# A macaron block of two routed layers around attention: where the routing weights of the second layer are multiplied in

### Which function is being tuned?

```python
x = L0_attn_x                                  # (16, 512, 128)
x = x + 0.5 * ffn(layernorm(x))
x = x + attention(layernorm(x))                # 16 heads of 64, rotary, causal
x = x + 0.5 * ffn(layernorm(x))                # the same weights again

def ffn(h):                                    # 32 experts of width 64, a shared one of width 128
    score = sigmoid(h @ gate_w.T)
    choice = score + bias                      # 4 groups of 8: the best 2 groups, then the top 8 experts
    w = 2.5 * picked_scores / sum(picked_scores)
    g, u = h @ expert_gate, h @ expert_up      # for every token and every expert
    return sum_e w[t, e] * ((silu(g) * u) @ expert_down[e]) + shared_mlp(h)
```

### What does the change do?

The routing weights of turn 2's pairs from 4 on and of turn 3's pairs from 8 on are transposed to rows of 32 experts, written to DRAM, and spread by DMA into SBUF tiles; VectorE multiplies them into the up product in its PSUM bank, ahead of the product with `hidden`, and these pairs have no broadcast matmul. In attention, routing of turn 2 takes other places among the head pairs on VectorE and GpSimd. In turn 0 the weighted pairs begin at step 8 and come two a step, the broadcast alternates between two banks, the second sequence's variance comes later, and the weights of two more steps are used in split form.

```diff
 DOWN_LAG = 3
-FIRST_WEIGHTED = {0: 10, 3: 5}
-CATCH_UP = 3
+FIRST_WEIGHTED = {0: 8, 3: 5}
+CATCH_UP = 2
+PE_WEIGHTED = {0: STEPS, 1: STEPS, 2: 3, 3: 7}
+W_TILES = 8
 RING = 8
...
-CHUNK_ORDER = (1, 2, 0, 3, 5, 4)
+CHUNK_ORDER = (1, 2, 0, 3, 4, 5)
 EARLY_CHUNKS = 2
-WHOLE_GATES = (0, 6, 7, 8, 9, 10, 11, 12)
+WHOLE_GATES = (0, 6, 7, 8, 9, 10)
 WHOLE_DOWNS = STEPS
...
+def by_pe(j):
+    turn, p = divmod(j, STEPS)
+    return 0 < p <= PE_WEIGHTED[turn]
+def by_dma(j):
+    return j % STEPS > PE_WEIGHTED[j // STEPS]
 def hidden_step(j):
...
     at = min(j + LAG, TURNS * STEPS - 1 - left // 2)
+    if by_dma(j):
+        n = PE_WEIGHTED[turn]
+        return max(j, turn * STEPS + n + LAG + (p - n) // CATCH_UP)
     return max(at, turn * STEPS + FIRST_WEIGHTED[turn] + (p - 1) // CATCH_UP) if turn in FIRST_WEIGHTED else at
...
+        first_by_dma = [k for k in range(TURNS * STEPS) if by_dma(k)]
+        def w_tile(k):
+            return early[first_by_dma.index(k) % W_TILES]
+        def wbc_bank(k):
+            return (wbc_ps, qk_ps)[k % 2] if k < STEPS else wbc_ps
...
         o_ps = misc_ps
-        norm_ps = (misc_ps, qk_ps, misc_ps, misc_ps, misc_ps, misc_ps)
-        var_ps_at = [qk_ps[:, 0:SUB]] * 3 + [up_ps[1][:, SPARE:SPARE + SUB], gate_ps[1][:, SPARE:SPARE + SUB],
+        norm_ps = (misc_ps, misc_ps, misc_ps, misc_ps, misc_ps, misc_ps)
+        var_ps_at = [qk_ps[:, 0:SUB], misc_ps[:, 0:SUB], qk_ps[:, 0:SUB],
+                     up_ps[1][:, SPARE:SPARE + SUB], gate_ps[1][:, SPARE:SPARE + SUB],
                                             qk_ps[:, 0:SUB]]
...
-            return k // STEPS * PAIRS + k % STEPS
+            return sum(by_pe(i) for i in range(k + 1))
...
-            if k % STEPS == 0:
+            if by_pe(k):
+                eng.wait_ge(hidden_up, routed(k))
+            else:
                 eng.wait_ge(up_used, k + 1)
-            else:
-                eng.wait_ge(hidden_up, routed(k))
...
                         sp.dma_start(inv_bc[m % 2][e * D:(e + 1) * D, :], line.broadcast_to([D, T])).then_inc(inv_in, 16)
+                def spread_weights(turn):
+                    rows = w_rows_dram[(turn - SEQS) * E:(turn - SEQS + 1) * E, :]
+                    sp.wait_ge(w_rows_up, turn - SEQS + 1)
+                    sp.dma_start(rows, w_rows[:]).then_inc(w_rows_out, 16)
+                    sp.wait_ge(w_rows_out, 16 * (turn - SEQS + 1))
+                    for k in first_by_dma:
+                        if k // STEPS == turn:
+                            i = first_by_dma.index(k)
+                            if i >= W_TILES:
+                                sp.wait_ge(up_weighted, i - W_TILES + 1)
+                            for e in range(2):
+                                row = 2 * (k % STEPS - 1) + e
+                                sp.dma_start(w_tile(k)[e * I:(e + 1) * I, :],
+                                             rows[row:row + 1, :].broadcast_to([I, T])).then_inc(w_tile_in[i % W_TILES], 16)
...
                     spread_inverse(m)
+                sp.wait_ge(s_ps, 6 * HEAD_PAIRS)
+                for turn in (SEQS, SEQS + 1):
+                    spread_weights(turn)
...
                         pe.wait_ge(x_loaded[n], 16)
+                        need(pe, logits_taken, n)
                     elif n < 4:
...
                         pe.wait_ge(centered, n + 1)
+                        pe.wait_ge(w_t_up, 1)
                     for j in range(SUB):
...
                         pe.wait_ge(consts, 16 * len(LATER))
+                        pe.wait_ge(centered, 2)
                     if r == 2:
...
                     last.then_inc(w_t_in_ps, 1)
+                    if r >= SEQS:
+                        if r == SEQS:
+                            pe.wait_ge(inv_t_up, HEAD_PAIRS)
+                        else:
+                            pe.wait_ge(var_taken, NORMS)
+                        for j in range(SUB):
+                            last = nc.tensor.transpose(qk_ps[0:E, j * P:(j + 1) * P], w_norm[:, j * E:(j + 1) * E], ident[:])
+                        last.then_inc(w_rows_ps, 1)
...
                         pe.wait_ge(w_t_up, g + 1)
-                        if g == 0:
-                            pe.wait_ge(up_used, FIRST_WEIGHTED[0])
                         if g == SEQS:
                             pe.wait_ge(e_dve, (UNITS - ON_ACT) * HEAD_PAIRS)
-                    need(pe, hidden_up, routed(k) - 1)
-                    nc.tensor.matmul(wbc_ps[:], sel_expert[:, (p - 1) * P:p * P], w_t[g % 2][:],
+                    if (g, p) == (0, 2):
+                        pe.wait_ge(up_used, FIRST_WEIGHTED[0] - 1)
+                    need(pe, hidden_up, routed(k) - (2 if k < STEPS else 1))
+                    nc.tensor.matmul(wbc_bank(k)[:], sel_expert[:, (p - 1) * P:p * P], w_t[g % 2][:],
                                      start=True, stop=True).then_inc(wbc_up, 1)
...
                     g, p = divmod(k, STEPS) if own else (None, None)
-                    weighted = [j for j in at_step(hidden_step, k, layer) if j % STEPS > 0]
+                    weighted = [j for j in at_step(hidden_step, k, layer) if by_pe(j)]
                     if own and k not in GATES_AHEAD:
...
                             center_mm(1)
-                        if p == 5:
+                        if p == FIRST_WEIGHTED[0]:
                             var_mm(1)
...
                     act.wait_ge(w_t_in_ps, r + 1)
-                    need(act, wbc_up, (r - 1) * PAIRS)
+                    need(act, wbc_up, routed((r - 1) * STEPS - 1) if r > 1 else 0)
                     copy(w_t[r % 2][:], w_t_ps(r)[:, 0:T]).then_inc(w_t_up, 1)
+                    if r >= SEQS:
+                        act.wait_ge(w_rows_ps, r - SEQS + 1)
+                        need(act, w_rows_out, 16 * (r - SEQS))
+                        copy(w_rows[:], qk_ps[0:E, :]).then_inc(w_rows_up, 1)
...
                         if p == 6:
+                            chunk_low(CHUNK_ORDER[4])
                             rstd_step(1)
                             diag_step(1)
-                            chunk_low(CHUNK_ORDER[4])
                             chunk_low(CHUNK_ORDER[5])
...
                         bring_back(2)
-                        scores_of(2)
                     if m == 14:
...
                         bring_back(1)
-                    if m == HEAD_PAIRS - 1:
                         mask_groups(2)
...
                         rotate(2 * (m + 2) + 1)
+                    if m == 12:
+                        scores_of(2)
...
                         need(dve, w_t_in_ps, r)
+                        need(dve, w_rows_ps, r - SEQS)
                         tt(norm3, raw3, inv3, ALU.mult)
...
                     h = hidden_at(j)
-                    nc.vector.tensor_mul(h[:], h[:], wbc_ps[:]).then_inc(hidden_up, 1)
+                    nc.vector.tensor_mul(h[:], h[:], wbc_bank(j)[:]).then_inc(hidden_up, 1)
...
                         maxima(0, SCORES_AT[k - 1])
-                    weighted = [j for j in at_step(hidden_step, k, layer) if j % STEPS > 0]
+                    weighted = [j for j in at_step(hidden_step, k, layer) if by_pe(j)]
                     for j in weighted[:-1]:
...
                         h = hidden_at(k)
+                        if by_dma(k):
+                            i = first_by_dma.index(k)
+                            dve.wait_ge(w_tile_in[i % W_TILES], 32 * (i // W_TILES + 1))
+                            nc.vector.tensor_mul(up_bank(k)[:], up_bank(k)[:], w_tile(k)[:]).then_inc(up_weighted, 1)
+                            dve.wait_ge(up_weighted, i + 1)
                         nc.vector.tensor_mul(h[:], h[:], up_bank(k)[:]).then_inc(up_used, 1)
...
                     if g == 0:
-                        if p == 6:
+                        if p == FIRST_WEIGHTED[0] + 1:
                             take_var(1)
...
                     inverse(m)
+                    if m == 12:
+                        routing(2, 2, 2)
+                    if m == 14:
+                        routing(2, 9, 13)
                     if more:
...
                         take_o(m - 1)
-                    if m == 14:
-                        routing(2, 3, 8)
                     if m == HEAD_PAIRS - 1:
-                        routing(2, 14, 22)
+                        routing(2, 23, 25)
                     if m + 2 < HEAD_PAIRS:
...
                         maxima(m + 1, 1)
-                    if m == HEAD_PAIRS - 1:
-                        routing(2, 23, 25)
                     if m % BURST == 0 and m > 0:
...
                         routing(2, 0, 1)
-                    if m == 12:
-                        routing(2, 2, 2)
-                    if m == 14:
-                        routing(2, 9, 13)
                     take_unit(m, 4)
...
                     take_unit(m, 5)
+                    if m == 13:
+                        routing(2, 3, 8)
+                    if m == 14:
```

(7 more changed lines are left out.)

### What did one profiled run look like?

The page is one execution under the profiler, slowest core; times in us unless marked ns, Lnnn a source line. Parts: engine busy times, 40 slices in busy tenths (PEclk is TensorE's granted clock), DMA queues, the critical chain, the costliest instruction groups (busy, mean ns, idle before and its releaser), DMA issues.

```text
span 410.8 us, 5834 instructions; the slowest of 8 cores (404.7 to 410.8 us)
## 1 busy us (share of the span) xinstructions
PE 380.4 (93%) x1797; PEld 234.5 (57%) x1797; DVE 267.3 (65%) x770; ACT 204.7 (50%) x495; POOL 177.8 (43%) x150
## 2 busy tenths in 40 slices
PE   5989899999987999999999999997949999999996
PEld 3553356666635555555555555654527567776773
DVE  0486469539867667767777467765665455887465
ACT  3372112456465656656666376562644344544442
POOL 0309300366763364444444247507300165662751
PEclk9999999999999999999999999999897999999999
DMA  7900000590000000100000000020441000000000
GB/s 212 320 34 2 0 0 2 172 340 0 2 0 0 28 27 28 26 28 3 26 27 28 26 28 26 26 86 21 128 154 28 0 2 0 1 2 26 1 2 26
DMA packets 7278, 19.35 MB, mean 47 GB/s; under 512 B 1648, under 2 KB 2416, under 8 KB 6992
## 3 DMA queue, kind: packets, MB, share of 16 engines
q1 hardware_dynamic: 6096, 15.63, 12.3%
q0 software_dynamic: 432, 3.15, 2.2%
q10 hardware_dynamic: 720, 0.20, 0.2%
HBM read 15.24 MB, written 3.74 MB: 46 GB/s over the span
## 4 chain that ended last, share of the span: by engine, by line
PE 46%; DVE 12%; POOL 8%; issue 6%; ACT 3%; DMA 2%; DVEq 0%; SPq 0%; POOLq 0%; ACTq 0%
PE misc_ps L747 7%; PE gate_or_scores L701 3%; PE up_or_scores L701 3%; PE weights_or_transposed L724 3%; PE qk_ps L454 3%; PE misc_ps L760 3%; DVE swapped L1410 2%; DMA inv_bc<-inv_scratch 2%; PE out_or_transposed L454 2%; POOL swapped L1137 2%; POOL hidden_lo L1061 2%; PE gate_or_scores L454 2%; PE up_or_scores L454 2%; PE out_or_transposed L456 2%; PE out_or_transposed L455 2%
## 5 line engine op out<-in xcount | busy, mean ns | idle before, releaser
L1061 POOL TENSOR_TENSOR hidden_lo<-hidden,hidden_hi 128x512 fp32r<-128x512 f32 x44 | 58.7, 1333 | 69.7 <-ACT hidden_hi L920 68.9
L914 ACT ACTIVATE hidden<-gate_or_scores 128x512 f32<-128x512 f32 x60 | 35.7, 597 | 77.1 <-PE gate_or_scores L456 64.0
L1366 DVE TENSOR_TENSOR hidden<-hidden,up_or_scores 128x512 f32<-128x512 f32 x60 | 41.0, 685 | 40.0 <-PE up_or_scores L456 32.2
L1137 POOL TENSOR_TENSOR swapped<-swapped,rot_q 128x512 f32<-128x512 f32 x16 | 20.5, 1282 | 64.0 <-DVE swapped L1410 64.0
L747 PE MATMUL misc_ps<-e_cols,v 128*64 128x512 f32 (+3 forms) x256 | 38.9, 444 | 6.9 <-DVE e_cols L1426 4.6
L1345 DVE TENSOR_TENSOR hidden<-hidden,weights_or_transposed 128x512 f32<-128x512 f32 x57 | 38.8, 680 | 7.1 <-PE weights_or_transposed L586 7.1
L1418 DVE CUSTOM_DVE_ANT_0 gate_or_scores<-gate_or_scores,mask 128x256 f32<-128x256 f32 (+2 forms) x64 | 29.8, 516 | 6.0 <-PE gate_or_scores L701 5.4
L1418 DVE CUSTOM_DVE_ANT_0 up_or_scores<-up_or_scores,mask 128x256 f32<-128x256 f32 (+2 forms) x64 | 29.7, 515 | 5.1 <-PE up_or_scores L701 4.2
L920 ACT CAST hidden_hi<-hidden 128x512 fp32r<-128x512 f32 x51 | 31.0, 614 | 3.3 <-PE out_or_transposed L456 2.1
L982 ACT COPY e_cols<-out_or_transposed 128x512 f32<-128x512 f32 x32 | 18.8, 589 | 27.1 <-PE out_or_transposed L724 27.1
L970 ACT ACTIVATE e_rows<-up_or_scores,neg_max 128x512 f32<-128x512 f32 (+2 forms) x48 | 23.9, 510 | 15.3 <-DVE neg_max L1418 15.3
(11 more groups left out here) (215 smaller groups left out, 893.3 us busy)
## 6 DMA issues: line engine op xcount, KB each, us to landing
inv_bc<-inv_scratch SPq DMA_DIRECT2D x32, 128.0 KB, 2.9
stage<-in_w_ffn SPq DMA_DIRECT2D x2, 768.0 KB, 11.6
stage<-in_w_attn SPq DMA_DIRECT2D x3, 512.0 KB, 5.3
w_split_scratch<-w SPq DMA_DIRECT2D x2, 768.0 KB, 11.5
w_split_scratch<-w SPq DMA_DIRECT2D x1, 1536.0 KB, 13.2
w<-w_split_scratch POOLq DMA_DIRECT2D x2, 768.0 KB, 5.3
w<-w_split_scratch POOLq DMA_DIRECT2D x1, 1536.0 KB, 9.6
stage<-in_w_ffn SPq DMA_DIRECT2D x2, 576.0 KB, 8.6
```

The lines of the kernel that those rows point to most:

```text
L914: nc.scalar.activation(hidden_at(k)[:], gate_ps[k % 2][:], ACT.Silu).then_inc(silu_done, 1)
L1061: tt(lo[:], hidden_at(k)[:], hi[:].bitcast(F32), ALU.subtract).then_inc(lo_up, 1)
L1137: tt(swapped[kind][:], swapped[kind][:], rot[kind][:, T:], ALU.mult).then_inc(sin_up, 1)
L1366: nc.vector.tensor_mul(h[:], h[:], up_bank(k)[:]).then_inc(up_used, 1)
```

### What were the times without the change?

| | before |
|---|---|
| time, median of 3 (lowest to highest) | 416.26 us (412.63 to 416.44) |
| profiled execution: its time, span of its slowest core | 412.63 us, 410.8 us |
| spans of the eight cores | 404.7 to 410.8 us |
| busy over the span: TensorE, VectorE, ScalarE, GpSimd | 380.4, 267.3, 204.7, 177.8 us |
| 290 to 310 us (20 us): TensorE, VectorE busy; granted clock | 14.66, 12.21 us; 0.93 |
| 310 to 320 us (10 us): the same | 9.77, 5.05 us; 0.80 |
| 340 to 350 us | 10.00, 6.30 us; 1.00 |
| 350 to 360 us | 10.00, 8.86 us; 1.00 |
| 360 to 370 us | 10.00, 8.89 us; 1.00 |
| 380 to 390 us | 10.00, 4.78 us; 1.00 |
| one product of VectorE, 128x512, by the broadcast weights (57 of them) | 680 ns |
| one product of VectorE, 128x512, by the up product (60 of them) | 685 ns |

### Faster or slower?

Faster: a run takes 2.6% less time than it did.

| | before | changed |
|---|---|---|
| median of 12 runs | 414.32 us | 403.43 us (401.99 to 405.91) |
| profiled execution: span of its slowest core | 410.8 us | 402.0 us |
| busy: TensorE, VectorE, ScalarE, GpSimd | 380.4, 267.3, 204.7, 177.8 us | 375.2, 268.3, 205.6, 177.1 us |

The ratio is 0.9742, with a 95% interval of 0.9715 to 0.9768; it leaves out executions that a slower state of the chip disturbed, and so gives 10.7 us off 414.3 where the two medians differ by 10.9.

The account below looks back on a forecast made before the run. TensorE was taken as the limit across the second routed layer, with VectorE a close second. Gains of 2.6 + 4 + 0.5 + 2 = 9.1 us off 416.3 gave 407 us, range 400 to 415.

Parts of the forecast that it names:

- Layer 2: Second routed layer: 22 broadcast matmuls out save 5.3 us, less at most 1.7 for transposes and about 1 for VectorE; net 2.6.
- Handover: Out of attention: reordering routing takes 4 of 6.1 us of TensorE waits, plus 0.5 us from matmuls at the higher clock.
- First turn: Turn 0: a second broadcast bank and the later variance remove waits of 3.9 us, of which 2 us were counted.
- The doubt: First turn: only 2 of 3.9 us of waits counted as gain, since the same engines stay full.
- The way to slower: Layer 2: late weights make VectorE hold the up bank; two stalls with falling clock give about 420 us; slower, chance 0.10.

### Why was the prediction near the time and wrong on its parts?

The prediction was 407 us, by 9.1 us off a kernel at 416.3: 2.6 from broadcast matmuls taken out of layer 2, 4 and 0.5 from waits and a lowered clock at the handover out of attention, 2 from the first turn. Measured were 403.4 us against 414.3, a ratio of 0.9742 (0.9715 to 0.9768), or 10.7 us. Total and direction held; the terms did not.

The main cause of the measured outcome is the order of the work, and not the weights spread by DMA. With the spread alone the kernel took 414.1 us, a ratio of 1.002 (0.998 to 1.005). With the two reorderings (turn 2's routing at other places among the head pairs, and the new plan of the first turn) and no spread it took 402.4 us, 0.973 (0.968 to 0.978).

**Layer 2: wrong.** The prediction took 22 matmuls at 0.24 us, 5.3 us, less 1.7 us for transposes and 1 us for VectorE, and kept 2.6 us. With the spread alone the layer took 88.7 us, against 88.5 (last value matmul of attention to last tile addition, means of the eight cores). What failed is the step that counted the removed matmuls as net time: it priced the transposes and VectorE, and not what the new order of the pairs does to GpSimd and to the end. Two low parts of `hidden` now stood ahead of turn 3's norm in GpSimd's queue, so TensorE waited 2.6 us for its diagonal where it had waited 0.7. The matmuls after it started 0.42 us apart, and the granted clock of those 5 us was 0.66. At the end the last pair's two products in a row on VectorE left TensorE idle for 1.6 us. Against the kernel with the reorderings and no spread, these two waits are 3.5 us longer on every core, and the shortfall of the granted clock times its duration, an estimate from the traces' clock rows, grew by 1.3 us (means of the cores: 1.0 us without the spread, 2.4 with it). That is 4.8 us, nearly all of the 5.3.

With the variance, root and diagonal of that norm made one step earlier, and nothing else moved, the changed kernel took 398.6 us, and layer 2 went from 91.0 to 86.7 us. That is 4.0 us less than the 90.7 us of the kernel with the reorderings and no spread; since that kernel keeps a wait of 0.7 us for the same diagonal, the spread itself is worth somewhat less than 4.0, an estimate of some 3 us, near the 2.6 forecast. So the order that came with the removed matmuls took back about what they were worth. The end's 1.6 us was not tried, nor VectorE's 9.3 of 10 us near 355 us.

**Handover: mechanism right in part, size too small.** The prediction named two waits of TensorE, 4.2 us for a copy behind routing on VectorE and 1.9 us for `k` behind routing's scores on GpSimd, and took 4 us for them and 0.5 for the clock. Both went, on all eight cores, and attention shrank by 7.8 us. The mis-sized term is the clock: its shortfall over attention, by the same estimate, was 2.8 us before (means of the cores, 0 to 5.1) and 0.0 after, where the waits were 3.2 us for such copies and 1.9 us for `k`; together 7.9 us. The copy stood not behind routing alone: ahead of both in VectorE's queue was the output of an earlier head pair, for whose inverse VectorE waited 0.7 to 4.0 us by core, and the prediction did not name it. With turn 2's routing put back the kernel took 409.5 us, so the order is worth 6.1 us net, of 8.3 us within attention.

**What the handover uncovered: not foreseen.** The difference between the 8.3 and the 6.1, 2.2 us, comes back at the start of layer 2, and does so without the spread too (90.7 against 88.5 us). VectorE's queue holds the last head pair's output ahead of turn 2's first two products, and that output waits for an inverse on its way through DRAM. The later routing had hidden that way; now VectorE sat idle for 3.2 us, and TensorE 1.9 us ahead of its next up product. With that output moved behind the two products the changed kernel took 399.5 us and layer 2 88.4 us. The Trainium skill, "PSUM — Partial Sum Buffer", section "Engine vs sequencer instructions", says that the queues of ScalarE, VectorE and GpSimd are strictly first in, first out. The trace agrees, in both queues: the product started 0.60 us after the start of the output that had waited 3.22 us ahead of it, and the root of the norm only after two low parts that took 2.73 us.

**First turn: mechanism right, size too small.** The prediction saw 3.9 us of waits for a broadcast bank and for a variance, and took 2, "since the same engines stay full". TensorE was not full there: all of these waits went, and turn 0 ended 5.0 us earlier. With the first turn put back the kernel took 408.9 us, 5.5 us more. The doubt was the mis-sized term. Part of the remaining 1.1 us is a term that the prediction left out: four products that the kernel before took whole, at 0.86 us each, are taken in split form at 0.70, an estimate of 0.6 us; no run changed this alone.

**The way to slower: not seen.** The prediction feared spread weights that land late. In the profile neither TensorE nor VectorE waited for a spread weight tile anywhere in layer 2; VectorE's first products with the spread tiles waited for ScalarE or for the up product.

That the total came near is luck, since the errors cancelled. In the means over the cores they were 5.3 us too little in all for the two reorderings as the traces show them (5.0 less 2, and 7.8 less 4.5, less the 1.0 us that turn 1 gave back), and 5.1 us too much for layer 2 (2.6 forecast as gain, 2.5 measured as loss, of which 2.2 came from the handover). By the runs, the first turn was worth 5.5 us, the routing's order 6.1, and the spread lost 1.0 (403.4 against 402.4 us, within the intervals of both): 10.6 us of the 10.7.

### What carries over to other kernels?

A matmul taken out of a full engine is worth its time only if the engines that feed it keep their order: look in each queue at what the new order puts ahead of a short chain such as a norm, and move that chain first. When a stall is removed, ask what it had been hiding, here a trip through DRAM that an in-order queue then put ahead of ready work. Change the order alone and the mechanism alone, since a total that fits can be two errors that cancel.

### What did the runs show of the hardware?

A short wait of TensorE could cost more than its length. In the changed kernel the wait of 2.6 us was followed by matmuls 0.42 us apart and a granted clock of 0.66 over 5 us on the slowest core, and by a fall of the clock on all eight; taking it away gave 4.3 us of layer 2. The clock did not fall after every such wait. After the wait of 1.6 to 2.1 us ahead of the up product it fell on three of the eight cores (0.66 from 310 to 315 us on the slowest), and taking that wait away gave 2.6 us. With the last head pair's output moved, the same wait of 2.6 us came with a lowered clock on four of the eight cores and with 1.00 throughout on the others. What else decides it these runs do not show. After the waits of 0.4 to 0.8 us ahead of the output burst in that kernel the clock stayed at 1.00. The Trainium skill, "TensorE: Matmul & The Clock Gate", section "What's actually happening", names two levels, 1.2 and 2.4 GHz. The trace agrees: 512 columns started 0.42 to 0.43 us apart at the lower and 0.23 to 0.24 us apart at the higher.
